# Token-halved stage ends and a folded value/output projection in a two-layer transformer block

**Trace summary.** The page is one execution under the profiler, slowest core; times in us unless marked ns, Lnnn a source line. Parts: engine busy times, 40 slices in busy tenths (PEclk is TensorE's granted clock), DMA queues, the critical chain, the costliest instruction groups (busy, mean ns, idle before and its releaser), DMA issues. The chain is left out here.

```text
span 1171.4 us, 15288 instructions
## 1 busy us (share of the span) xinstructions
PE 1075.8 (92%) x5476; PEld 715.8 (61%) x5476; DVE 816.9 (70%) x1159; ACT 618.6 (53%) x856; POOL 213.4 (18%) x165
## 2 busy tenths in 40 slices
PE   7889899998999998789999899999999878999997
PEld 6443333333333334478888587878878746788885
DVE  7578888888888862666666774764647367777766
ACT  3337777767777775412222553643545235666663
POOL 4200101101001000234442000000000035544430
PEclk8879999999999999989999999999999998999999
DMA  4000000000000000333331100000000021945442
GB/s 137 0 1 1 1 1 1 1 1 1 1 1 1 1 1 1 109 112 96 115 109 35 32 19 1 4 13 0 4 1 1 1 58 46 216 138 149 136 124 64
DMA packets 27624, 50.73 MB, mean 43 GB/s; under 512 B 7184, under 2 KB 14096, under 8 KB 27568
## 3 DMA queue, kind: packets, MB, share of 16 engines
q1 hardware_dynamic: 27568, 49.99, 14.6%
HBM read 48.61 MB, written 1.38 MB: 43 GB/s over the span
## 5 line engine op out<-in xcount | busy, mean ns | idle before, releaser
L801 DVE TENSOR_REDUCE ac_mxp<-ps 128x2 f32<-128x1024 f32 (+1 forms) x337 | 311.0, 963 | 56.4 <-PE ps L617 56.3
L776 ACT ACTIVATE ac_p<-ps 128x1024 f32<-128x1024 f32 x256 | 248.0, 1024 | 69.7 <-PE ps L628 66.4
L617 PE MATMUL ps<-a_kk,ac_qa 64*128 64x512 f32 x512 | 163.9, 477 | 35.6 <-DVE ac_mxp L801 31.0
L617 PEld LDWEIGHTS ps<-a_kk,ac_qa 64*128 64x128 f32 x512 | 68.8, 188 | 150.0 <-DVE ac_mxp L801 120.1
L1282 ACT ACTIVATE e_a<-ps 128x512 f32<-128x512 f32 x102 | 61.1, 599 | 159.9 <-PE ps L325 159.2
L628 PE MATMUL ps<-ac_qb,a_kk 64*128 64x512 f32 x512 | 136.8, 437 | 3.2 <-ACT ac_p L776 1.6
L642 PE MATMUL ps<-ac_p,a_vall 128*32 128x512 f32 x1024 | 136.8, 608 | 0.1
L1196 DVE TENSOR_TENSOR e_hl<-e_hf,e_hh 128x512 fp32r<-128x512 f32 x96 | 99.1, 1072 | 43.3 <-ACT e_hh L1301 42.7
L325 PE MATMUL ps<-h_hi,e_wh 128*128 128x512 f32 x272 | 109.7, 403 | 0.0
L325 PE MATMUL ps<-h_lo,e_wh 128*128 128x512 f32 x272 | 108.9, 400 | 0.0
L325 PE MATMUL ps<-h_hi,e_wl 128*128 128x512 f32 x272 | 107.8, 396 | 0.0
(11 more groups left out here) (265 smaller groups left out, 1858.8 us busy)
## 6 DMA issues: line engine op xcount, KB each, us to landing
e_cwb<-e_cwd SPq DMA_DIRECT2D x64, 256.0 KB, 3.8
e_raw<-in_experts SPq DMA_DIRECT2D x34, 256.0 KB, 2.7
e_cwb<-e_cwd SPq DMA_DIRECT2D x16, 512.0 KB
e_raw<-in_experts SPq DMA_DIRECT2D x17, 384.0 KB, 3.2
mo_w<-in_wmod SPq DMA_DIRECT2D x2, 1536.0 KB, 8.4
x_tok<-in_x SPq DMA_DIRECT2D x2, 512.0 KB, 4.7
out_x<-s_o SPq DMA_DIRECT2D x2, 512.0 KB, 3.2
ap_rk<-in_rep_k SPq DMA_DIRECT2D x1, 512.0 KB, 8.6
```

Of the source, the lines that this page charges most:

```text
L617: last = nc.tensor.matmul(ps[:, bank + i, :], qa[rows, u % 2, j * P:(j + 1) * P], kk[g % 2][rows, h, half * HALF:(half + 1) * HALF], start ...
L776: nc.scalar.activation(probs[:, step % SLOTS, pair::2, :], ps[:, bank:bank + 2, :], ACT.Exp, scale=SCALE).then_inc(score_free, 1)
L801: nc.vector.tensor_reduce(flat[:, p:p + size], ps[:, bank:bank + size, :], AX.X, ALU.max)\
```

**Old kernel.**

| | before |
|---|---|
| median of the runs | 1174.05 us |
| the profiled execution, its own time | 1173.22 us |
| its span in the profile | 1171.4 us |
| PE busy | 1075.8 us (92%) |
| DVE busy | 816.9 us (70%) |
| ACT busy | 618.6 us (53%) |
| mean granted TensorE clock | 0.975 |

**Reference program.**

```python
h = layernorm(x) * (1 + ca) + sa;  x = x + ga * attn0(h)    # 32 heads of 8, 8 kv heads, then @ Wo
h = layernorm(x) * (1 + cb) + sb;  x = x + gb * ffn0(h)     # router + 16 gated experts + 1 shared
h = layernorm(x) * (1 + ca') + sa'; x = x + ga' * attn1(h)  # four attentions in a row, below
h = layernorm(x) * (1 + cb') + sb'; x = x + gb' * ffn1(h)   # router + 64 experts (two to a unit) + shared

def attn1(x):
    for i in range(4):                                      # one head of width 256
        q, k, v = x @ Wq[i] + bq[i], x @ Wk[i] + bk[i], x @ Wv[i] + bv[i]
        x = softmax(q @ k.T / 16) @ v @ Wo[i] + bo[i]
```

**Modification.**

- `norm` is replaced by `NormPart`, the norm of one half of the tokens. The first half of a norm is made in the block of the stage before, the second half is turned in there and finished in the block of the stage behind (`begun`, `before`). The dummy matmuls of three norms go; the first norm keeps three.
- The first attention's output projection is in halves, and its block holds the first half of the norm behind it.
- The expert stages begin with the up-products of the first half, then the logits of the first half, the rest of the norm, the logits of the second half. At their end the down-products of the last units are ordered by halves, with the first half of the next norm (or of the store) between them.
- In the second attention Wv[i] @ Wo[i] is made on the chip (`fold`), with bv[i] @ Wo[i] + bo[i] as bias. The values are then the layer's output, and `project_out` goes; v is projected with the product in high and low parts, three matmuls a chunk where there were two.
- The store is part of the last expert block.

The core of the diff (`turn_in`, `turn_back`, `stats` and the others do what the same lines of `norm` did, for four tiles; the operations of ScalarE and VectorE follow the order of TensorE's):

```diff
+class NormPart:
...
+    def turn_in(self, pe):
+        for j in range(4):
+            for c in range(NC):
+                last = self.nc.tensor.transpose(
+                    self.chip.ps[:, self.token_banks[j // 2], (j % 2) * D + c * P:(j % 2) * D + (c + 1) * P],
+                    self.chip.xT[:, c, self.half * HALF + j * P:self.half * HALF + (j + 1) * P], self.chip.ident[:])
+            if j % 2:
+                last.then_inc(self.tok_ready, 1)
+
+    def turn_back(self, pe):
+        pe.wait_ge(self.xn_act, 2 * self.k + 2)
+        pe.wait_ge(self.xn_dve, 2 * self.k + 2)
+        for c in range(NC):
+            for j in range(4):
+                last = self.nc.tensor.transpose(self.chip.ps[:, self.back_banks[c], j * P:(j + 1) * P],
+                                                self.xn[:, j, c * P:(c + 1) * P], self.chip.ident[:])
+            last.then_inc(self.back_ready, 1)
...
+    def stats(self, dve):
+        nc, order = self.nc, self.order(dve)
+        for j in range(4):
+            if j % 2 == 0:
+                dve.wait_ge(self.tok_ready, 2 * self.k + j // 2 + 1)
+            order.mark(nc.vector.bn_stats(self.st[:, j, :], self.tokens(j)))
...
+    def root(self, act):
+        act.wait_ge(self.var_ready, self.k + 1)
+        self.nc.scalar.activation(self.sd[:], self.var[:], ACT.Sqrt).then_inc(self.sd_ready, 1)
+
...
+    def done(self, eng):
+
+        eng.wait_ge(self.lo_ready, NC * self.k + NC)
...
+                ao.turn(pe, half, T_BANKS[half])
+            for half in range(NH):
+                ao.products(pe, half, M_BANKS[half])
+            ao.done(pe, 0)
+            parts[0].turn_in(pe)
+            parts[0].turn_back(pe)
+            ao.done(pe, 1)
+            parts[1].turn_in(pe)
+
+        @block.vector
+        def _(dve):
+            ao.split(dve, nc.vector)
+            for half in range(NH):
+                ao.keep_lo(dve, half, T_BANKS[half])
+            ao.residual(dve, 0, M_BANKS[0])
+            parts[0].stats(dve)
+            parts[0].invert(dve)
+            parts[0].scale_dve(dve)
+            ao.residual(dve, 1, M_BANKS[1])
+            parts[0].finish_dve(dve)
+
...
-            router.logits(pe)
+                    up_of(e, pos % S, half, e * 2 + half, half, True)
+                    down_of((pos - LAG) % S, half, (e - LAG) * 2 + half, (2 * (pos - LAG) + half) % RINGS)
+
+            for e in range(NP):
+                up(e, 0)
+            router.logits(pe, 0)
+            down(0, 0)
+            begun.turn_back(pe)
+            for d in range(1, NP):
+                down(d, 0)
+            begun.done(pe)
+            router.logits(pe, 1)
+            up(0, 1)
             router.turn_scores(pe)
+            for e in range(1, NP):
+                up(e, 1)
+            for d in range(NP):
+                down(d, 1)
+            if mod:
+                mod.products(pe, router.BANK + 1)
+            for e in range(NP, STATIC):
+                for half in range(2):
+                    up(e, half)
+                    if e - LAG >= NP:
+                        down(e - LAG, half)
                 if e == exp.turn_after:
                     if mod:
                         pe.wait_ge(mod.kept, 1)
                     router.turn(pe)
...
+            if TU:
+                first, second = n_units - 2, n_units - 1
+                up(first, 0)
+                down(first - LAG, 0)
+                up(second, 0)
+                down(first - LAG, 1)
+                up(first, 1)
+                for d in range(n_units - TD, n_units):
+                    down(d, 0)
+                up(second, 1)
+                pe.wait_ge(added, NC)
+                next_parts[0].turn_in(pe)
+                for d in range(n_units - TD, n_units):
+                    down(d, 1)
+                next_parts[0].turn_back(pe)
+                pe.wait_ge(added, 2 * NC)
+                next_parts[1].turn_in(pe)
+            else:
+                for d in range(n_units - LAG, n_units - TD):
+                    for half in range(2):
+                        down(d, half)
+                for d in range(n_units - TD, n_units):
+                    down(d, 0)
+                for d in range(n_units - TD, n_units - 1):
+                    down(d, 1)
+                turn_out(pe, 0)
+                down(n_units - 1, 1)
+                turn_out(pe, 1)
...
 
+            begun.stats(dve)
+            begun.invert(dve)
+            begun.scale_dve(dve)
+            for e, half in plain:
+                times_up(e, half)
+            begun.finish_dve(dve)
             router.choose(dve, between)
             router.keep(dve)
             for e, half in after:
...
+            def fold(i, bank):
+
+                pe.wait_ge(vo_in, i * 32 + 32)
+                pe.wait_ge(bv_ready, i + 1)
+                for m in range(NC):
+                    for k in range(NC):
+                        nc.tensor.matmul(ps[:, bank, m * D:(m + 1) * D], w_raw[:, 2, k, m * P:(m + 1) * P],
+                                         w_raw[:, 3, k, :], start=(k == 0), stop=(k == NC - 1))
+                for c in range(NC):
+                    for k in range(NC):
+                        last = nc.tensor.matmul(ps[:, bank + 1, c:c + 1], w_raw[:, 3, k, c * P:(c + 1) * P],
+                                                bv[:, k:k + 1], start=(k == 0), stop=(k == NC - 1))
+                last.then_inc(vo_mm, 1)
+
             def project_v(half):
 
...
                 for bank in range(2):
                     for u in range(2):
                         rows = slice((half * 4 + bank * 2 + u) * P, (half * 4 + bank * 2 + u + 1) * P)
                         last = two_parts(ps[:, T_BANK + bank, u * D:(u + 1) * D],
-                                         [x[:, k, rows] for k in range(NC) for x in (chip.h_hi, chip.h_lo)],
-                                         [w[:, 2, 0, :], w[:, 2, 0, :], w[:, 2, 1, :], w[:, 2, 1, :]])
+                                         [x[:, k, rows] for k in range(NC) for x in (chip.h_hi, chip.h_hi, chip.h_lo)],
+                                         [x[:, k, :] for k in range(NC) for x in (vo_hi, vo_lo, vo_hi)])
                     last.then_inc(v_mm, 1)
 
             def layer(i, last_layer):
...
-                def values(half, c):
+                def values(half, c, first=0, last=NJ):
+
+                    chunks = range(first, last)
                     pe.wait_ge(t_lo, i * NJ + 4 * (half + 1))
+                    if half:
+                        pe.wait_ge(o_lo, i * OB + (2 + c))
+                    elif last_layer:
+                        pe.wait_ge(vo_lo_done, LAST * 2 + 2)
+                    else:
+                        pe.wait_ge(vo_lo_done, i * 2 + 4)
                     cc = slice(c * P, (c + 1) * P)
-                    three_parts(ps[:, O_BANK + c, :], nc,
-                                lambda k: v_hi[:, k, cc], lambda k: v_lo[:, k, cc],
-                                lambda k: pt_hi[:, k, halfcols(half)], lambda k: pt_lo[:, k, halfcols(half)],
-                                range(NJ)).then_inc(o_mm, 1)
-
-                def project_out(half):
-                    pe.wait_ge(o_lo, i * OB + NC * (half + 1))
-                    if half:
-                        pe.wait_ge(f_lo, i * OB + (1 + NC))
-                    else:
-                        pe.wait_ge(s_exp, i * NJ + 7)
-                        pe.wait_ge(wo_ready, i + 1)
-                    for c in range(NC):
-                        wc = [w[:, 3, k, c * P:(c + 1) * P] for k in range(NC)]
-                        two_parts(ps[:, SECOND + c, :], [wc[0], wc[0], wc[1], wc[1]],
-                                  [x[:, k, halfcols(half)] for k in range(NC) for x in (a_hi, a_lo)])\
-                            .then_inc(f_mm, 1)
-
-                pe.wait_ge(f_lo, i * OB + 1)
+                    mm = three_parts(ps[:, O_BANK + c, :], nc,
+                                     lambda k: v_hi[:, k, cc], lambda k: v_lo[:, k, cc],
+                                     lambda k: pt_hi[:, k, halfcols(half)], lambda k: pt_lo[:, k, halfcols(half)],
+                                     chunks, opens=(first == 0), closes=(last == NJ))
+                    if last == NJ:
+                        mm.then_inc(o_mm, 1)
+
+                pe.wait_ge(o_lo, i * OB + 1)
                 project(K_SECOND)
-                pe.wait_ge(pj_lo, i * PJ + 4)
+                pe.wait_ge(pj_lo, i * PJ + 2)
                 project(Q_SECOND)
                 pe.wait_ge(v_los, i * VB + VB // 2)
                 project_v(1)
...
                     scores(j)
                     if j >= 2:
                         turn(j - 2)
-                    if j >= NJ - 2:
-                        values(0, j - (NJ - 2))
+                    if j == FOLD_STEP and not last_layer:
+                        fold(i + 1, O_BANK)
+                values(0, 0)
                 turn(NJ - 2)
-                project_out(0)
```

(186 more changed lines are left out.)

858 lines of the change are left out of this document (508 added, 350 removed).

**Effect.** The changed kernel takes 1179.9 us (median of 13 runs, 1175.46 to 1183.14), against 1174.05 us before (13 runs, 1171.7 to 1179.94). The profiled execution took 1178.59 us, with a span of 1176.8 us.

What follows compares the result with a forecast made beforehand. TensorE was taken to bound the kernel inside stages, waiting between them for the norm's small operations. Terms 9 + 2 + 1 + 7 + 2 = 21 us off 1174 gave 1153 us, range 1140 to 1165 us.

Steps and rivals of the forecast that it cites:

- First expert stage: Start of the first expert stage: 1 us less, the second half's chain and the router's choice staying serial.
- strongest rival: Both expert stages: later router's choice makes TensorE wait longer for weights, lower clock after; 1177 us; chance of slower 0.04.
- Second attention: Second attention: 9 us less, 4.5 us net from the fold, the rest mostly from waits that go.
- count of the fold: Second attention: 14.9 us less for 64 matmuls, 7.4 us more in v projection, about 3 us for four folds.
- The third and fourth norm: Third: 2 us less, half chains some 10 us each; fourth: 7 us less, first half hidden under last layer's value products.
- The store: The store made in halves: 2 us less.

**Why the prediction was wrong.**

**The main cause.** The kernel became 5.6 us slower instead of 21 us faster because the beginning of the first expert stage grew by 14.35 us (from the first turn of the output projection to the first down-product with a router's weight, 67.57 to 81.92 us). The change put the next layer's modulation products, 48 of one column each, ahead of unit 1's up-products on TensorE, while the gating of unit 1 stayed in the middle of the router's choice on VectorE. (The router's choice is a chain of small operations on VectorE; a gating multiplies the two halves of a unit's up-products; unit 1 is the first with a router's weight.) VectorE's timeline shows its instructions in the program's order, the choice's next operation only behind the gating at 518.88 us. So the choice stood idle for 18.7 us, took 30.55 us instead of 19.63, and TensorE waited 6.6 us for its result. With the products back behind unit 1 and everything else of the change kept, the kernel took 1171.13 us, 0.9973 of the time before (0.9953 to 0.9992). With the gatings moved out of the choice instead and TensorE's order left alone, it took 1171.83 us (0.9983, 0.9968 to 0.9997). Either repair takes the changed kernel from slower than before to a little faster, 0.2 to 0.3%; neither comes near the 1153 us that were forecast.

**First expert stage: forecast 1 us less, measured 14.35 us more.** This is the step that failed. The prediction said that "the second half's chain and the router's choice stay serial", and took the choice at its length of before. It read TensorE's and VectorE's orders each by itself, and never asked which instruction of TensorE each gating inside the choice waits for. About 10.9 us of the 14.35 are the longer choice; 4.0 us are its later start (the scores were turned 37.2 us after the end of the heads' last transposes instead of 33.2: 460.27 to 497.47 us, before 457.05 to 490.24 us); 0.6 us came back behind the choice (15.0 us from its end to the first weighted down-product instead of 15.6). With the products put back the stretch was still 5.4 us longer than before, and with the gatings moved out 4.0 us, near that later start; no run takes it away as well, so that it is the cause of this rest is not shown. The prediction named a slower kernel, 1177 us, as its strongest rival, by a later start of the choice in both expert stages, an up-product having come ahead. In the first stage the place was right and the mechanism was not: with the scores turned ahead of that up-product the choice began 2.6 us earlier and TensorE's wait stayed at 6.60 us.

**Second attention: forecast 9 us less, measured 17.6 us less.** The mechanism was right, the size too small. A looped layer took 68.4 us from scores to scores (674.46 to 742.89) and takes 65.45 us (695.81 to 761.26): three times 3.0 us. The last layer went from 62.35 us to 53.5 us, 8.85 us less, though half of the next norm's transposes now stand in it. It lost its output projection (16 products, 3.7 us at 0.23 us each), waits of 0.8, 2.4 and 1.6 us, and seven products at 0.43 us from start to start, the 1.2 GHz level, behind the 2.4 us wait; the prediction had the waits for the whole attention and not what the clock costs behind one. Its count of the fold has a slip that changes nothing: 64 products at 0.23 us are 14.7 us, not 14.9, so the net is 4.3 us, not 4.5. The Trainium skill (TensorE: Matmul & The Clock Gate, "Wait — 56ns, not 53.3ns?") gives 426.7 ns from start to start for 512 columns at the lower level, with which the trace's 0.43 us agrees, and 215.7 ns at the higher, where this kernel's products are 0.23 us apart.

**The third and fourth norm: forecast 2 and 7 us less, measured 3.8 and 1.1 us more.** (The third stands in front of the second attention, its stretch reaching from the first stage's first weighted down-product to the attention's first scores; the fourth stands behind the attention, its stretch reaching from there to the second stage's first weighted down-product.) The half chain is not half as long. The fourth norm took 17.2 us from the turn of all tiles (943.05) to the first logits behind it (960.25); its second half alone takes 15.4 us (946.49 to 961.92). It has the same chain of small dependent operations, and beside it the first unit's ScalarE work, a table load and GpSimd's products. The prediction said that most of the chain is fixed, and yet booked 7 us for hiding the first half of the fourth norm. But the router needs both halves, and its choice is what the first weighted unit waits for: in both kernels TensorE waited for the weights, 3.07 us before and 6.84 us after. So the scores were turned 22.4 us behind the attention's end before and 21.5 us after (941.93 to 964.33 and 945.65 to 967.12), and the up-products now made meanwhile only moved a wait. What this start gained, the choice lost: it took 25.2 us instead of 22.9. The likely reason is GpSimd, whose work now begins 1.3 us after the choice instead of 4.7, and beside which VectorE's operations on 128 x 64 to 128 x 256 mostly took 0.95 to 1.5 us instead of 0.2 to 0.4. With the scores turned ahead of the first unit's second up-products GpSimd began 4.8 us after the choice, the choice took 21.7 us, and the stretch behind the attention took 54.2 us instead of 57.8 (56.7 before the change). So in this stage the up-product ahead of the scores did cost, 3.6 us in the trace, but not as the rival had it: the choice began no later than before, it met GpSimd's work earlier. The attention and the fourth norm together were forecast at 16 us less and measured at 16.6 us less; this is luck, one term too small and the other with the wrong sign. In front of the second attention the stretch of 152.67 us instead of 148.89 holds two norm halves one behind the other, with idle times of TensorE of 2.5, 1.9, 2.1 and 2.2 us (the 2.1 us are for the fold's bias), and the v projection's 16 added matmuls of 0.12 us.

**The first norm: not in the forecast, 3.29 us more in the trace** up to the first product of the heads (0.4 us of it because the input came later). Its two halves' small operations run one behind the other on VectorE, and TensorE waited 3.3 us for the modulation columns ahead of both halves. With the wait left ahead of the second half alone that wait is gone and the heads began 2.55 us earlier, part of which lies within what this start varies by from trace to trace; the kernel took 1178.43 us, ratio 1.0046 (1.0029 to 1.0062), not to be told from 1.0048.

**The store: forecast 2 us less, measured 0.6 us more** for the whole stretch behind the second stage's first weighted down-product. No run takes the store's change alone.

**Dummy matmuls.** The `keep_busy` products of three norms went with the change and the mean granted clock fell from 0.975 to 0.958. No run puts them back, so what this cost alone is open, and so is what the fold or the norms' halves are worth alone, since no run has one without the other. The modulation products at a granted clock of 0.50 took 10.23 us instead of 6.16 us, but with those 10.23 us left as they were the gatings' move alone gave back what the change had lost.

**What to carry to other kernels.**

When work is moved on one engine, list for every instruction of the other engines that stands in a long chain what it waits for, and check that nothing was put ahead of that: a filler on TensorE becomes an idle time on VectorE when a chain holds an instruction that waits for what stands behind the filler. To halve a norm by tokens hides only what a consumer does not need whole: where a router or a next norm waits for both halves, the second half's chain of small operations is nearly as long as the whole, 15.4 us against 17.2 us here. Look also at what GpSimd does beside a chain of small VectorE operations once the chain's place has moved. And work that fills a wait is worth nothing until the chain that ends the wait gets shorter.

**What the runs showed of the hardware.**

- Two `tensor_tensor` of VectorE on 128x512, 0.68 us each alone, took 3.65 us beside two `tensor_tensor` of GpSimd on 128x768, with the second norm half turned back earlier. The Trainium skill (GPSIMD Engine Reference, "1. Specifications") says that GpSimd's SBUF interfaces are shared with VectorE, with contention for VectorE instructions with two SBUF inputs, and the trace agrees. In the first choice operations of 128 x 32 elements went from 0.18 us to as much as 1.68 us beside GpSimd, among them `tensor_scalar` with a single input in SBUF; in the second choice a `tensor_tensor` of 128 x 128 went from 0.28 to 1.34 us, and the whole choice took 21.7 or 25.2 us, as GpSimd's work began 4.8 or 1.3 us after it.
- 48 one-column products, with their weight loads, took 10.23 us at a granted clock of 0.50. They took 7.86 us at 0.66 with 24 more products between TensorE's last wait and them, 7.13 us at 0.74 with the norm's second half turned back earlier, and 6.16 us at 0.86 in the kernel before. The wait of 3.33 us ahead of them was the same in the kernels with 10.23 and 7.13 us, so the length of that wait alone does not tell the clock.
